# Graph attention and a two-expert feed-forward: the copies of the expert weights change engine

## The chip, the cores and the metric

One core of a Trainium2 chip runs the kernel. Its engines are TensorE (PE; its weight loads are shown as PEld), VectorE (DVE), ScalarE (ACT), GpSimd (POOL) and SyncE (SP), each with an instruction queue of its own that it works through in order; they wait for each other by semaphores. The metric is the device time of one execution in microseconds (us), lower is better. The kernel before has a median of 445.74 us over three runs.

## The reference

The input is 64 graphs of 128 nodes with 128 features each. A graph stage adds attention over each graph's neighbours; its output is normalised and goes through a feed-forward with 8 experts, of which each node uses its best two:

```
x = x + gnn(layernorm(x), adj)
x = x + ffn(layernorm(x))

# ffn, for each of the 8192 nodes
probs = softmax(x @ gate_w + gate_b)          # 8 experts
top2_vals, top2_idx = top_k(probs, 2)         # their weights, not scaled to 1
for e in range(8):
    h = gelu(x @ W1[e] + b1[e])               # 128 -> 256
    out += cw[:, e] * (h @ W2[e] + b2[e])     # 256 -> 128
```

Everything is fp32.

## The kernel before, in words

The program has two stages. The graph stage works through 32 pairs of graphs and takes more than half of the time. In it each node finds its two experts, and its row is scattered to a place in device memory (`slots`) that belongs to its pair of experts. A short plan follows. It cuts the nodes into tiles of 128 that share one pair of experts and writes a table `desc`: for each tile, where its rows start, and one word with the offsets of both experts' weights.

The expert stage, whose first transposes show at about 260 us, walks 82 tiles. For tile t:

- SyncE brings the 128 rows into `rin` (a ring in `held`), four tiles ahead.
- VectorE normalises them into `nx` (L1299), three tiles ahead, and notes where they go back (`goes_to`, L1301).
- TensorE transposes `nx` into PSUM (L596), ScalarE copies that to `xT` (L768), both two tiles ahead.
- TensorE multiplies `xT` with the first weights of the two experts, the stationary operand being `w1_t` (L578, in the helper `hidden`): expert a into one bank (shown as `quad`), expert b into another (`bank`).
- ScalarE applies the gelu with the bias `b1_T` (L778), two instructions for each expert.
- TensorE multiplies with the second weights (L585, `back`), one tile later.
- VectorE adds it all: `ra` and `rb` (L1283) are the row plus the weighted `b2` of both experts, `rc` and `ro` (L1287) add the weighted results, two tiles later.
- GpSimd scatters `ro` to the output (L890).

`w1_t` is there because the stationary operand of a matmul is read at a fixed place, while the experts of a tile are known only at run time. So the [128, 256] block of each of the two experts is copied from `w1_sb`, at an offset held in a register, into `w1_t`, a ring of four tiles (`RW`). In the kernel before VectorE does this (`stage_w1`, L1275 to L1280), one tile ahead, behind `rb` of tile t. `expert_offsets` (L321) loads the word from `desc` into registers; each engine that needs offsets does it for itself, once a tile.

The order of each engine's work is the order of the code in its `step2`, which is unrolled for all 82 tiles. `tile_after(eng, name, t)` makes an engine wait until the semaphore of that name has counted tile t. The steps start at t = -3 (`AHEAD`), in which only the parts that run ahead do anything. A second walk, for plans with more than 82 tiles, stands behind a branch and isn't run here.

Of the kernel before, what the change touches and what calls it, by code (L numbers as in the profile page):

```python
# [5 lines left out]
def graph_block_kernel(  # L6
# [36 lines left out]
    ACT = mybir.ActivationFunctionType  # L43
    AX = mybir.AxisListType
    ds = bass.ds
# [4 lines left out]
    HID = w1.shape[2]  # L50
# [27 lines left out]
    with ctx:  # L78
# [37 lines left out]
        w1_sb = sb("w1_sb", [D, E * HID])  # L116
# [81 lines left out]
        R2, RO, RIN, RW = 4, 8, 16, 4  # L198
        w1_t = sb("w1_t", [D, RW, 2, HID])
        rin = held[:, 0:RIN * ROW].rearrange("p (t c) -> p t c", c=ROW)  # L200
        goes_to = sb("goes_to", [P, RIN, 1], i32)
        nx = sb("nx", [P, R2, D])
        xT = sb("xT", [D, R2, P])
        hT = sb("hT", [P, R2, 2 * KC, P])
        ra = sb("ra", [P, R2, D])
        rb = sb("rb", [P, R2, D])
        rc = sb("rc", [P, R2, D])
        ro = sb("ro", [P, RO, D])
# [30 lines left out]
        R = {n: sem("r_" + n) for n in batch_names}  # L239
        s_ve = sem("s_ve")  # L240
        s_scat = sem("s_scat")
        names2 = "to wt nx T1 xT L1a L1b hTa hTb L2 ra rb rc ro".split()
        Q = {n: sem("q_" + n) for n in names2}
        q_in = [sem(f"q_in{r}") for r in range(RIN)]
        q_out = [sem(f"q_out{r}") for r in range(RO)]
# [31 lines left out]
        def tile_after(eng, name, t):  # L277

            eng.wait_ge(Q[name], t + 1)
# [21 lines left out]
        AHEAD, BEHIND = 3, 2  # L301
# [91 lines left out]
        def _(pe):  # L393
# [181 lines left out]
            def hidden(t, j, bank_j, name):  # L575

                for c in range(KC):
                    last = mm(bank_j[:, c * P:(c + 1) * P], w1_t[:, t % RW, j, c * P:(c + 1) * P], xT[:, t % R2, :],  # L578
                              start=True, stop=True)
                last.then_inc(Q[name], 1)  # L580
# [8 lines left out]
            def step2(t, span):  # L589
                if t + 2 in span:  # L590

                    u = t + 2
                    if u >= 2:
                        tile_after(pe, "xT", u - 2)
                    tile_after(pe, "nx", u)
                    nc.tensor.transpose(bank[u % 2][:, 0:P], nx[:, u % R2, :], ident[:, :]).then_inc(Q["T1"], 1)  # L596
                if t in span:

                    offsets[t] = expert_offsets(pe, t)
                    tile_after(pe, "xT", t)  # L600
                    tile_after(pe, "wt", t)
                    if t >= 2:
                        tile_after(pe, "hTa", t - 2)
                    hidden(t, 0, bank[2 + t % 2], "L1a")
                    if t >= 2:
                        tile_after(pe, "hTb", t - 2)
                    hidden(t, 1, bank[4 + t % 2], "L1b")
                if t - 1 in span:

                    u = t - 1  # L610
                    if u >= 2:
                        tile_after(pe, "ro", u - 2)
                    tile_after(pe, "hTa", u)
                    back(u, 0)
                    tile_after(pe, "hTb", u)
                    back(u, 1).then_inc(Q["L2"], 1)
# [9 lines left out]
        def _(act):  # L626
            fn = nc.scalar.activation
# [130 lines left out]
            act.wait_ge(s_desc, 1)  # L758
            experts = {}

            def step2(t, span):
                if t + 2 in span:

                    u = t + 2
                    if u >= R2:
                        tile_after(act, "L1b", u - R2)
                    tile_after(act, "T1", u)
                    fn(xT[:, u % R2, :], bank[u % 2][:, 0:P], ACT.Copy).then_inc(Q["xT"], 1)  # L768
                if t in span:

                    if t == span.start:
                        experts[t] = expert_offsets(act, t)
                    if t >= R2:
                        tile_after(act, "L2", t - R2)
                    for j, (bank_j, has_hidden, has_gelu) in enumerate(((bank[2 + t % 2], "L1a", "hTa"), (bank[4 + t % 2], "L1b", "hTb"))):
                        tile_after(act, has_hidden, t)
                        for c in range(KC):
                            last = fn(hT[:, t % R2, j * KC + c, :], bank_j[:, c * P:(c + 1) * P], ACT.Gelu,  # L778
                                      bias=b1_T[:, ds(experts[t][j] + c, 1)])
                        last.then_inc(Q[has_gelu], 1)  # L780
                if t + 1 in span and t in span:
                    experts[t + 1] = expert_offsets(act, t + 1)

            def walk(span):
                for t in steps(span):
# [116 lines left out]
        def _(dve):  # L902
            v = nc.vector
# [368 lines left out]
            experts = {}  # L1272


            def stage_w1(t):  # L1275
                if t >= RW:
                    tile_after(dve, "L1b", t - RW)
                for j, e in enumerate(experts[t]):
                    last = v.tensor_copy(w1_t[:, t % RW, j, :], w1_sb[:, ds(e, HID)])  # L1279
                last.then_inc(Q["wt"], 1)  # L1280

            def add_b2(u, j, dst, prior, name):
                v.scalar_tensor_tensor(dst[:, u % R2, :], b2_bc[:, ds(experts[u][j], D)], rin[:, u % RIN, C_WA + j:C_WA + j + 1],  # L1283
                                       prior, ALU.mult, ALU.add).then_inc(Q[name], 1)
# [5 lines left out]
            def step2(t, span):  # L1290
# [11 lines left out]
                                    unused[:, u:u + 1], ALU.bitwise_or).then_inc(Q["to"], 1)  # L1302
                if t == span.start:
                    experts[t] = expert_offsets(dve, t)
                    stage_w1(t)
                if t in span:

                    add_b2(t, 0, ra, rin[:, t % RIN, 0:D], "ra")
# [7 lines left out]
                    add_b2(t, 1, rb, ra[:, t % R2, :], "rb")  # L1316
                if t + 1 in span and t in span:
                    experts[t + 1] = expert_offsets(dve, t + 1)
                    stage_w1(t + 1)
                if u in span:  # L1320
                    if u >= RO:

# [35 lines left out]
```

## Time and profile before

| | |
|---|---|
| timed runs | 445.34, 445.74, 446.15 us (median 445.74) |
| profiled execution | 444.83 us, of which 443.1 us are the span from its first to its last instruction |
| TensorE busy | 395.9 us (89%) |
| VectorE busy | 377.2 us (85%) |
| ScalarE busy | 307.1 us (69%) |
| GpSimd busy | 277.6 us (63%) |
| weight copies on VectorE (L1279) | 164 instructions, 41.3 us |
| gelus on ScalarE (L778) | 328 instructions, 51.6 + 51.4 us |
| chain that ended last | PE 36%, issue 4%, POOL 4%, DVE 3% of the span |

Busy time counts an engine as busy while any of its instructions is under way. Instructions overlap on all engines: the next one starts before the last has ended. So the sum of durations says more than the time that they take, and what one more instruction costs is better read from the distance between two starts. The ends of matmuls are modelled, and TensorE can be called busy through a short wait. Work of an engine's own sequencer (register loads, register arithmetic, waits) does not count as busy; idle time that nothing else explains is named "issue".

### The profile page before, as it was taken

What the parts mean: (1) busy time and instruction counts of PE and PEld (TensorE: products, weight loads), DVE (VectorE), ACT (ScalarE), POOL (GpSimd) and SP (SyncE); (2) the same over time, 40 slices, a digit from 0 to 9 for tenths busy, and PEclk for the clock granted to TensorE, in tenths of its full rate; (3) what the DMA queues carried; (4) which work ended last, traced back from release to release, by engine and by line L of the source; (5) the groups of instructions that cost most, each with busy time, mean ns of one, the idle gap of its engine ahead of it and who ended that gap; (6) DMA issues with size and microseconds to landing.
All of it is one profiled execution on the core that took longest, in us unless ns stands there. A gap on an engine that the chain in (4) does not pass through costs nothing. (4 is left out here: it accounts for less than half of the span.)

```text
span 443.1 us, 16057 instructions
## 1 busy us (share of the span) xinstructions
PE 395.9 (89%) x4179; PEld 332.8 (75%) x4179; DVE 377.2 (85%) x1892; ACT 307.1 (69%) x1118; POOL 277.6 (63%) x288
## 2 busy tenths in 40 slices
PE   4899999999999999999963249999999999999990
PEld 3577777777777777777642139999999999999980
DVE  2567899999999999999977747999989999998980
ACT  2777898888888888888733126767667676767750
POOL 5544566888888888888877702545555554545551
PEclk9999999999999999999975558999999999999996
DMA  4610923551221210000000122222222212221000
GB/s 122 158 49 28 232 66 118 163 117 53 69 69 51 68 58 27 23 20 29 21 25 34 57 71 61 67 63 60 61 67 69 74 52 72 70 63 47 18 25 5
DMA packets 43709, 28.84 MB, mean 65 GB/s; under 512 B 7720, under 2 KB 41012, under 8 KB 43617
## 3 DMA queue, kind: packets, MB, share of 16 engines
q1 hardware_dynamic: 38656, 19.09, 16.6%
q0 software_dynamic: 4672, 8.67, 5.9%
q8 instruction: 39, 0.64, 0.6%
q14 instruction: 54, 0.43, 0.3%
q10 hardware_dynamic: 288, 0.00, 0.0%
HBM read 17.07 MB, written 11.85 MB: 65 GB/s over the span
## 5 line engine op out<-in xcount | busy, mean ns | idle before, releaser
L890 POOL DMA_INDIRECT out_dram<-ro,goes_to x82 | 88.4, 1078 | 91.0 <-DVE goes_to L1301 86.8
L854 POOL TENSOR_TENSOR pw<-ve,neg_half 128x14 f32<-128x14 f32 (+4 forms) x40 | 88.3, 2208 | 6.2 <-POOL ve L847 3.4
L585 PE MATMUL bank<-w_sb,hT 128*128 x656 | 87.5, 277 | 0.0
L585 PEld LDWEIGHTS bank<-w_sb,hT 128*128 128x128 f32 x656 | 80.7, 194 | 0.1
L778 ACT ACTIVATE hT<-quad,b_T 128x128 f32<-128x128 f32 x164 | 51.6, 365 | 39.7 <-PE quad L578 39.6
L874 POOL DMA_INDIRECT slots<-rows,slot x64 | 64.8, 1013 | 17.3 <-issue 16.7
L578 PE MATMUL quad<-xT,w_t 128*128 128x128 f32 x328 | 56.4, 295 | 2.2 <-DVE w_t L1279 1.3
L1279 DVE COPY w_t<-w_sb 128x256 f32 x164 | 41.3, 293 | 13.3 <-issue 11.7
L778 ACT ACTIVATE hT<-bank,b_T 128x128 f32<-128x128 f32 x164 | 51.4, 373 | 0.4 <-PE bank L578 0.4
L578 PEld LDWEIGHTS quad<-xT,w_t 128*128 128x128 f32 x328 | 43.8, 194 | 10.0 <-issue 2.2
L578 PE MATMUL bank<-xT,w_t 128*128 128x128 f32 x328 | 50.9, 279 | 0.0
L955 DVE TENSOR_TENSOR held<-att,quad 128x512 f32<-128x512 f32 x64 | 42.6, 679 | 7.5 <-ACT att L687 7.5
L578 PEld LDWEIGHTS bank<-xT,w_t 128*128 128x128 f32 x328 | 44.1, 195 | 0.0
L768 ACT ACTIVATE xT<-quad 128x128 f32<-128x128 f32 x82 | 22.8, 278 | 28.4 <-PE quad L596 28.3
L862 POOL TENSOR_TENSOR xb<-xin,lnb_bc 128x256 f32<-128x256 f32 x32 | 23.4, 731 | 17.0 <-DVE rows L1035 15.8
L1299 DVE TENSOR_SCALAR nx<-held 128x128 f32<-128x128 f32 x82 | 27.6, 337 | 4.3 <-DMA held<-slots 4.2
L1287 DVE SCALAR_TENSOR_TENSOR rc<-bank,held,rb 128x128 f32<-128x128 f32 x82 | 28.2, 343 | 3.1 <-PE bank L585 3.0
L466 PE MATMUL quad<-q_leak,kl 32*128 32x128 f32 x512 | 29.0, 296 | 0.0
L1287 DVE SCALAR_TENSOR_TENSOR ro<-bank,held,rc 128x128 f32<-128x128 f32 x82 | 28.2, 344 | 0.5
L1283 DVE SCALAR_TENSOR_TENSOR rb<-b_bc,held,ra 128x128 f32<-128x128 f32 x82 | 28.0, 342 | 0.5 <-issue 0.2
L1283 DVE SCALAR_TENSOR_TENSOR ra<-b_bc,held 128x128 f32<-128x128 f32 x82 | 28.2, 344 | 0.0
L519 PE MATMUL bank<-gatewc,rT 128*128 128x137 f32 x128 | 22.4, 300 | 5.6 <-ACT lgs L727 5.6
(172 smaller groups left out, 1015.0 us busy)
## 6 DMA issues: line engine op xcount, KB each, us to landing
held<-slots SPq DMA_DIRECT2D x82, 68.0 KB, 1.9
xin<-in_x_dram SPq DMA_DIRECT2D x32, 128.0 KB, 2.7
adjin<-in_adj_dram SPq DMA_DIRECT2D x32, 128.0 KB, 2.3
slots<-filler SPq DMA_DIRECT2D x1, 1904.0 KB, 8.7
out_dram<-ro,goes_to POOLq DMA_INDIRECT x82, 2.4
w_sb<-in_L_ffn_W_dram SPq DMA_DIRECT2D x1, 1024.0 KB
slots<-rows,slot POOLq DMA_INDIRECT x64, 2.4
b_bc<-in_L_ffn_b_dram SPq DMA_DIRECT2D x1, 512.0 KB
```

The costliest lines, as they stand in the source:

```text
L466: last = mm(quad[:, h, g * N:(g + 1) * N], kl[rng, j % 3, g, :], q[rng, j % 3, g, :], start=(part == 0), stop=(part == 1), skip_group_chec ...
L578: last = mm(bank_j[:, c * P:(c + 1) * P], w1_t[:, t % RW, j, c * P:(c + 1) * P], xT[:, t % R2, :], start=True, stop=True)
L585: last = mm(bank[6 + u % 2][:, j * D:(j + 1) * D], hT[:, u % R2, j * KC + c, :], w2f[:, ds(offsets[u][j] + c * D, D)], start=(c == 0), sto ...
L778: last = fn(hT[:, t % R2, j * KC + c, :], bank_j[:, c * P:(c + 1) * P], ACT.Gelu, bias=b1_T[:, ds(experts[t][j] + c, 1)])
L854: gp.tensor_tensor(pw[:, s % PR, lo:hi], ve[:, s % VR, lo:hi], neg_half[:, lo:hi], ALU.pow).then_inc(S["pw"], 1)
L874: gp.indirect_dma_start(out=slots, out_offset=bass.IndirectOffsetOnAxis(ap=slot[:, g:g + 1], axis=0), in_=rows[:, g, :], in_offset=None, b ...
L890: gp.indirect_dma_start(out=out_rows, out_offset=bass.IndirectOffsetOnAxis(ap=goes_to[:, u % RIN, :].bitcast(u32), axis=0), in_=ro[:, u % ...
L955: v.tensor_tensor(adjhT[:, j % 4, two, :, :].rearrange("p h g n -> p h (g n)"), att[:, j % 2, two, :, :].rearrange("p h g n -> p h (g n)") ...
L1279: last = v.tensor_copy(w1_t[:, t % RW, j, :], w1_sb[:, ds(e, HID)])
L1283: v.scalar_tensor_tensor(dst[:, u % R2, :], b2_bc[:, ds(experts[u][j], D)], rin[:, u % RIN, C_WA + j:C_WA + j + 1], prior, ALU.mult, ALU.a ...
L1287: v.scalar_tensor_tensor(dst, bank[6 + u % 2][:, j * D:(j + 1) * D], rin[:, u % RIN, C_WA + j:C_WA + j + 1], prior, ALU.mult, ALU.add).the ...
L1299: v.tensor_scalar(nx[:, u % R2, :], row[:, 0:D], row[:, C_MEAN:C_MEAN + 1], row[:, C_RSTD:C_RSTD + 1], ALU.subtract, ALU.mult).then_inc(Q[ ...
```

## The change

The two weight copies of a tile move from VectorE to ScalarE. They become activations with the function Copy, in a `stage_w1` of ScalarE's. In ScalarE's step t they stand behind the gelus of tile t and copy the weights of tile t + 2; the offsets of tile t + 2 are loaded just before, where those of t + 1 were loaded. The copies of the first two tiles stand at the very start of its walk (t = -3). Each of the two copies now counts a semaphore of its own (`wta`, `wtb`), and TensorE waits for the second just before the matmuls of the second expert.

```diff
-        names2 = "to wt nx T1 xT L1a L1b hTa hTb L2 ra rb rc ro".split()
+        names2 = "to wta wtb nx T1 xT L1a L1b hTa hTb L2 ra rb rc ro".split()
...
                     tile_after(pe, "xT", t)
-                    tile_after(pe, "wt", t)
+                    tile_after(pe, "wta", t)
                     if t >= 2:
                         tile_after(pe, "hTa", t - 2)
                     hidden(t, 0, bank[2 + t % 2], "L1a")
+                    tile_after(pe, "wtb", t)
...
+            def stage_w1(t):
+                if t >= RW:
+                    tile_after(act, "L1b", t - RW)
+                for j, has_w1 in enumerate(("wta", "wtb")):
+                    fn(w1_t[:, t % RW, j, :], w1_sb[:, ds(experts[t][j], HID)], ACT.Copy).then_inc(Q[has_w1], 1)
+
             def step2(t, span):
+                if t == span.start - AHEAD:
+                    for w in range(span.start, min(span.start + 2, span.stop)):
+                        experts[w] = expert_offsets(act, w)
+                        stage_w1(w)
...
-                    if t == span.start:
-                        experts[t] = expert_offsets(act, t)
...
-                if t + 1 in span and t in span:
-                    experts[t + 1] = expert_offsets(act, t + 1)
+                if t + 2 in span and t in span:
+                    experts[t + 2] = expert_offsets(act, t + 2)
+                    stage_w1(t + 2)
...
-            def stage_w1(t):
-                if t >= RW:
-                    tile_after(dve, "L1b", t - RW)
-                for j, e in enumerate(experts[t]):
-                    last = v.tensor_copy(w1_t[:, t % RW, j, :], w1_sb[:, ds(e, HID)])
-                last.then_inc(Q["wt"], 1)
...
                 if t == span.start:
                     experts[t] = expert_offsets(dve, t)
-                    stage_w1(t)
...
                 if t + 1 in span and t in span:
                     experts[t + 1] = expert_offsets(dve, t + 1)
-                    stage_w1(t + 1)
```

ScalarE's queue in the steady part, before: one tile, from its `xT` (written for tile t + 2) through the four gelus to the offset load and the next `xT`. `w_t` in these lists and in the profile is `w1_t`, `b_T` is `b1_T`; TENSOR_LOAD is the load of the word with the offsets, REGISTER_ALU and ISA are register arithmetic.

```order
L768 ACTIVATE xT<-quad 128x128 [waits q_T1,q_L1b]
L778 REGISTER_ALU [waits q_L1a,q_L2]
L778 ISA
L778 ACTIVATE hT<-quad,b_T 128x128
L778 ISA
L778 ACTIVATE hT<-quad,b_T 128x128
L778 ISA [waits q_L1b]
L778 ACTIVATE hT<-bank,b_T 128x128
L778 ISA
L778 ACTIVATE hT<-bank,b_T 128x128
L323 TENSOR_LOAD desc
L768 ACTIVATE xT<-quad 128x128 [waits q_T1,q_L1b]
```

The same piece of ScalarE's queue now, from the second expert's gelus on (L787 are the gelus, L779 is `xT`):

```order
L787 REGISTER_ALU [waits q_L1b]
L787 ACTIVATE hT<-bank,b_T 128x128
L787 ISA
L787 ACTIVATE hT<-bank,b_T 128x128
L323 TENSOR_LOAD desc
L766 REGISTER_ALU [waits q_L1b]
L766 ISA
L766 ACTIVATE w_t<-w_sb 128x256
L766 ISA
L766 ACTIVATE w_t<-w_sb 128x256
L779 ACTIVATE xT<-quad 128x128 [waits q_T1,q_L1b]
```

Between the last gelu of a tile and the next `xT` there now stand two copies, with register work and a wait for L1b of the tile that had the ring's place before.

VectorE's queue in the steady part, before, from `ra` of a tile to the next `nx`:

```order
L1283 SCALAR_TENSOR_TENSOR ra<-b_bc,held 128x128
L1287 SCALAR_TENSOR_TENSOR rc<-bank,held,rb 128x128 [waits q_L2,q_rb]
L1283 REGISTER_ALU [waits q_ra]
L1283 SCALAR_TENSOR_TENSOR rb<-b_bc,held,ra 128x128
L323 TENSOR_LOAD desc
L1279 REGISTER_ALU [waits q_L1b]
L1279 ISA
L1279 COPY w_t<-w_sb 128x256
L1279 ISA
L1279 COPY w_t<-w_sb 128x256
L1287 SCALAR_TENSOR_TENSOR ro<-bank,held,rc 128x128 [waits q_rc]
L1299 TENSOR_SCALAR nx<-held 128x128 [waits q_in7,q_T1]
```

VectorE's queue at the same place now (L1286 are `ra` and `rb`, L1290 `rc` and `ro`, L1302 is `nx`):

```order
L1286 SCALAR_TENSOR_TENSOR ra<-b_bc,held 128x128
L1290 SCALAR_TENSOR_TENSOR rc<-bank,held,rb 128x128 [waits q_L2,q_rb]
L1286 ISA [waits q_ra]
L1286 SCALAR_TENSOR_TENSOR rb<-b_bc,held,ra 128x128
L323 TENSOR_LOAD desc
L1290 SCALAR_TENSOR_TENSOR ro<-bank,held,rc 128x128 [waits q_rc]
L1302 TENSOR_SCALAR nx<-held 128x128 [waits q_in7,q_T1]
```

Both copies are gone from between the load and `ro`; the load itself stays, since `ra` and `rb` of the next tile need the offsets.

## Rows read from the trace of the kernel before

**Rows 1.** Stretches: busy us of PE, PEld, DVE, ACT, POOL; PEclk, DMA, GB/s.

```profile
261.00:268.00 7.00, 5.70 (x27) 5.51 (x27) 4.12 (x17) 2.95 (x10) 0.00 (x0) 0.50 0.38 91
276.00:422.00 146.00, 145.13 (x1221) 138.01 (x1221) 133.90 (x574) 101.77 (x358) 77.89 (x72) 1.00 0.22 60
```

**Rows 2.** Timeline, TensorE, early: start, duration, engine, line, [idle before <-releaser].

```profile
270.00 0.27 PE L596 MATMUL quad<-ident,nx 128*128 128x128 f32 x1
270.11 0.61 PE L578 MATMUL quad<-xT,w_t 128*128 128x128 f32 x4
...
273.79 0.27 PE L596 MATMUL quad<-ident,nx 128*128 128x128 f32 x1
```

**Rows 3.** Timeline, three engines, one step of the steady part.

```profile
340.79 0.35 DVE L1287 SCALAR_TENSOR_TENSOR ro<-bank,held,rc 128x128 f32<-128x128 f32 x1
...
340.82 0.27 PE L596 MATMUL quad<-ident,nx 128*128 128x128 f32 x1
...
340.97 0.68 PE L578 MATMUL quad<-xT,w_t 128*128 128x128 f32 x4
...
341.19 0.28 ACT L768 ACTIVATE xT<-quad 128x128 f32<-128x128 f32 x1 [0.16 <-PE quad L596]
...
341.63 0.35 DVE L1287 SCALAR_TENSOR_TENSOR rc<-bank,held,rb 128x128 f32<-128x128 f32 x1
...
341.89 0.34 DVE L1283 SCALAR_TENSOR_TENSOR rb<-b_bc,held,ra 128x128 f32<-128x128 f32 x1
341.90 0.63 ACT L778 ACTIVATE hT<-quad,b_T 128x128 f32<-128x128 f32 x2 [0.43 <-PE quad L578]
341.94 1.06 PE L585 MATMUL bank<-w_sb,hT 128*128 x8
...
342.39 0.49 DVE L1279 COPY w_t<-w_sb 128x256 f32 x2 [0.15 <-issue]
342.42 0.63 ACT L778 ACTIVATE hT<-bank,b_T 128x128 f32<-128x128 f32 x2
...
342.80 0.34 DVE L1287 SCALAR_TENSOR_TENSOR ro<-bank,held,rc 128x128 f32<-128x128 f32 x1
...
342.95 0.52 PEld L578 LDWEIGHTS quad<-xT,w_t 128*128 128x128 f32 x4
```

**Rows 4.** Timeline, VectorE, the second copy of a longer step.

```profile
328.48 0.29 DVE L1279 COPY w_t<-w_sb 128x256 f32 x1 [0.22 <-issue]
```

**Rows 5.** Timeline, TensorE: the fifth transpose of the stage, and the last.

```profile
267.98 0.39 PE L596 MATMUL quad<-ident,nx 128*128 128x128 f32 x1
...
424.48 0.27 PE L596 MATMUL quad<-ident,nx 128*128 128x128 f32 x1
```

**Rows 6.** ScalarE's groups: shapes, count, busy us, mean ns of one, idle before.

```profile
L643 ACT ACTIVATE nrm<-xin,pw 128x128 f32<-128x128 f32 x64 | 23.0, 426 | 4.0 <-POOL pw L854 4.0
L768 ACT ACTIVATE xT<-quad 128x128 f32<-128x128 f32 x82 | 22.8, 278 | 28.4 <-PE quad L596 28.3
...
L694 ACT ACTIVATE degT<-quad 128x256 f32<-128x256 f32 x32 | 12.3, 384 | 10.0 <-PE quad L475 8.4
```

**Rows 7.** Timeline, ScalarE, graph stage: copies that follow each other without idle time.

```profile
122.53 0.72 ACT L643 ACTIVATE nrm<-xin,pw 128x128 f32<-128x128 f32 x2
...
126.13 0.37 ACT L658 ACTIVATE q_leak<-bank 128x256 f32<-128x256 f32 x1
126.40 0.38 ACT L659 ACTIVATE q_rest<-bank 128x256 f32<-128x256 f32 x1
```

**Rows 8.** Timeline, TensorE, start of the expert stage.

```profile
260.77 0.45 PE L596 MATMUL quad<-ident,nx 128*128 128x128 f32 x1 [0.30 <-DVE nx L1299]
262.52 1.19 PE L578 MATMUL quad<-xT,w_t 128*128 128x128 f32 x4 [1.30 <-DVE w_t L1279]
```

**Rows 9.** The offset load, by engine: count, duration ns min/median/max, first and last start.

```profile
L323 PEldq TENSOR_LOAD <-desc x82: 295/302/490, 260.8 to 427.2; - x82
...
L323 ACTq TENSOR_LOAD <-desc x82: 273/276/473, 261.3 to 427.8; - x82
```

## The prediction

> **What bounds the kernel now.** I read the stretches first: the busy time of each engine over the steady part of the expert stage, 276 to 422 us [rows 1]. TensorE is busy 145.13 of 146.00 us at the full clock, VectorE 133.90, ScalarE 101.77, GpSimd 77.89. That looks like a kernel bound by TensorE, and the chain of waits names TensorE too. But busy time of overlapping matmuls doesn't show small gaps, so next I read the distance between steps in the timeline. A step of TensorE is one transpose (L596), four matmuls at L578 and four at L585 (two records each for the matmuls in fp32). Early in the stage, the transposes stand at 270.00 and 273.79 with one between them: 1.895 us a step, with L578 0.11 us behind the transpose [rows 2]. At 340 us the same work takes 2.01 us a step, and L578 comes 0.15 us behind its transpose [rows 3]. TensorE is called fully busy in both. So it has 0.12 us a step to give, and something else sets 2.01.
>
> That something is VectorE. Between two of its `ro` rows, 340.79 and 342.80, lies the same 2.01 us [rows 3]. The only idle time named in its shown work is 0.15 us "issue" in front of the two weight copies (L1279): the copies need an expert's offset that the engine's own sequencer has just loaded. The copies end at 342.39 + 0.49 = 342.88, and TensorE's weight load for that tile follows at 342.95 [rows 3]. TensorE waits for the copy, and the copy stands in VectorE's full queue. The early stretch ran faster because VectorE still had a lead there, from TensorE's slow start of the stage. Some steps are longer still, because VectorE loses time inside the pair of copies (0.22 us "issue" at 328.48) [rows 4].
>
> From the fifth transpose (267.98, tile 4) to the last of the 82 (424.48, tile 81) lie 77 steps in 156.50 us, 2.032 each [rows 5].
>
> **The change, part by part.**
>
> *VectorE loses both copies.* In the order its load still stands behind `rb`, but `ro` follows it directly. From the first copy's start to `ro` are 342.80 - 342.39 = 0.41 us, so VectorE's step falls to about 1.60 us [rows 3]. That is 0.3 us under TensorE's, enough to hide its hiccups. VectorE is then early nearly everywhere and waits for L585's result. What is late next is either TensorE (1.895) or ScalarE, which takes the copies.
>
> *ScalarE gains two copies of 128x256 a tile, in its one queue between the last gelu and the next tile's `xT`.* I add up start-to-start distances, because its instructions overlap. Four gelus: the first pair starts at 341.90, the second at 342.42 without idle time between, so 0.52 a pair and 1.04 in all [rows 3]. One copy out of PSUM of 128x256: 126.13 to 126.40, 0.27 [rows 7]. `xT` is half as wide: `degT` (256 wide) lasts 384 ns and `xT` 278, so 128 columns are worth 0.106 us and `xT` steps on by about 0.16 [rows 6, 7]. The new copy reads SBUF, which no 256-wide copy on this engine does. From below it costs as a PSUM copy, 0.27. From above it costs as `nrm`, which reads SBUF but also a scale from memory: two take 0.72 and one lasts 0.426, so one steps on by 0.29; with 0.106 for 128 more columns that is 0.40 [rows 6, 7]. In between: `nrm` steps on 0.29 and a gelu, with a pointer operand too but from PSUM, 0.26, so SBUF is worth 0.03 to 0.04, and the copy 0.31. I take 0.31, since the scalar operand is the only part of `nrm` that the copy lacks.
>
> The copies also stand behind a load of the offset, now of tile t + 2. The load itself was there before and takes ScalarE 276 ns [rows 9]; new is that an instruction right behind it needs it. On VectorE, `rb` to first copy is 0.50 us instead of the 0.26 from `rc` to `rb`, so such a load costs at most 0.24 when exposed [rows 3]. On ScalarE it is sent while the second pair of gelus, 0.52 us of work, is being executed; it is ready as the engine comes free. So 0 to 0.24, and I take 0, by the gelus that hide it.
>
> Sum for ScalarE: 1.04 + 2 x 0.31 + 0.16 = 1.82 us. Low end 1.04 + 0.54 + 0.16 = 1.74; high end 1.04 + 0.80 + 0.16 + 0.24 = 2.24. Taken at 1.82 it is under TensorE's 1.895, by little. The idle time that pays for it is what ScalarE has now: 0.16 before `xT` and 0.43 before the first gelu of every tile [rows 3].
>
> *Does the queue delay anyone?* Behind the copies stand `xT` of tile t + 3 and its gelus. `xT` is asked for two steps later, so a delay of 0.3 us there is free. Gelus: the second pair ends at 342.42 + 0.63 = 343.05, and TensorE reads them in the next step's L585, at 341.94 + 2.01 = 343.95 [rows 3]; 0.9 us of cover. The copies for t + 2 end about a step before TensorE asks. The wait for L1b of t - 2 is long satisfied, and the one more wait on TensorE (`wtb`) is for a copy of the same age. All cost nothing while ScalarE's step is below 1.895; without that cover each hundredth above costs 77 x 0.01 = 0.8 us.
>
> *Gain of the steady part:* 156.50 - 77 x 1.895 = 156.50 - 145.92 = 10.6 us.
>
> *The start of the stage.* TensorE's third transpose starts at 260.77, and then it waits 1.30 us for the first weight copy, until 262.52 [rows 8]. That copy was in VectorE's queue behind four tiles of `nx`. ScalarE now copies tiles 0 and 1 as soon as the plan is there, while it has nothing else to do, so only TensorE's own offset load is left (at most 490 ns [rows 9]) and some register work: a start near 261.5, 1.0 us earlier. TensorE runs at half clock here (granted 0.50 from 261 to 268, which is 1.2 of 2.4 GHz), and the first transpose that is shorter, 0.39 us, starts at 267.98 [rows 1, 5]. If the rise comes 1.0 us earlier with the work, the gain is 1.0; if it stays at its time, the earlier 1.0 us is done at half speed and 0.5 is left; if it comes earlier by more, each us of half clock saves 0.5. I take 1.0, from 0.5 to 2.
>
> *The end* is unchanged: the steps after the last transpose hold no transpose and run at TensorE's pace already.
>
> Sum: 10.6 + 1.0 = 11.6 us. The profiled execution took 444.83 us, so 433.2 against it. The three timed runs have a median of 445.74, 0.9 above it; against that the forecast is 434.1 us.
>
> **The rivals.**
>
> *ScalarE becomes the bound, but a mild one.* If the copy costs the 0.40 of the upper bound with the load hidden, ScalarE's step is 1.04 + 0.80 + 0.16 = 2.00; if the copy is 0.31 and half of the load shows, 1.94. The gain of the steady part is then 77 x (2.032 - 2.00) = 2.5 to 77 x (2.032 - 1.94) = 7.1, and with the start 3.5 to 8.1: 442.2 to 437.6 us, 440 in the middle. For it: 1.82 leaves only 0.075. Against it: it needs a scalar operand's cost where there is none, or a load that 0.52 us of gelus don't cover. The Trainium skill, "ScalarE: Activation LUTs", section "What ACT_TABLE_LOAD costs", says that an activation takes 186 ns plus 0.833 a column, 93 more for a pointer operand, and overlaps its neighbour by 93; an estimate from that page is 4 x 0.294 + 2 x 0.306 + 0.200 = 1.99 a step, and 441 us. The trace disagrees where it can be seen: a gelu steps on by 0.26 [rows 3], not 0.294; the page's price for the copy is near mine.
>
> *ScalarE becomes a worse bound than VectorE was: slower.* Place: between the last gelu and the next `xT`. Both ends high, a copy of 0.40 and the load exposed at 0.24, give 2.24 a step: 77 x (2.24 - 2.032) = 16.0, less 1.0 at the start, 460.7 us. It decides from 2.05 a step on, where the start no longer pays for it. For it: the same load does show in VectorE's queue at every tile. Against: there `rb` has to wait for `ra` before it can be sent, so nothing is queued to cover the load; on ScalarE the gelus are.
>
> *Nothing but the start is gained.* The early 1.895 is no lasting pace, and something besides VectorE holds 2.01: 445.74 - 1.0 = 444.7. For it: only two such steps are shown. Against: GpSimd is busy half of the stretch [rows 1], and the 2.01 matches VectorE's queue to the hundredth.
>
> **How the numbers follow.** Forecast 0.70, mild bound 0.14, slower 0.11, nothing but the start 0.05. The likeliest time is 434.1; its own range is 432.2 (clock up earlier) to 437 (a ScalarE step up to 1.93). The range must leave out at most 2 in 10: it reaches over most of the mild bound, 432.0 to 440.5. About 0.2%, 0.9 us, is what a measurement here can tell from no change. Faster by more: 0.70 + 0.14 = 0.84; within: 0.05; slower: 0.11.
>
> **What would show it.** Right: transposes 1.90 apart from 270 to 412 us, without the longer steps; VectorE idle before `rc`, waiting for L585; ScalarE nearly without idle time, a copy stepping on by about 0.31; the first L578 near 261.5. Wrong: ScalarE without any idle time and steps above 1.9 (copy or load dearer); a gap named "issue" in front of its first copy; TensorE waiting for `hT` or `w1_t`; steps still at 2.01 with VectorE waiting.

## The result, and the profile after

The changed kernel takes 434.54 us (median of four runs, 433.36 to 435.17); the kernel before takes 445.54 beside it (444.72 to 446.15). The ratio is 0.975, with an interval of 0.972 to 0.978: faster, by 11.0 us. The forecast was 434.1.

The profiled execution took 433.36 us, with a span of 431.5. Against the profiled execution before (444.83, span 443.1) that is 11.6 us less span, and it can be split at two transposes. Here is TensorE's timeline of after at the fifth transpose of the stage and at the last, the answer to [rows 5]:

```profile
266.30 0.27 PE L596 MATMUL quad<-ident,nx 128*128 128x128 f32 x1
...
412.28 0.27 PE L596 MATMUL quad<-ident,nx 128*128 128x128 f32 x1
```

Between them lie 77 steps in 145.98 us, 1.896 each; before it was 156.50 us. So the steady part gave 10.52 us. The fifth transpose itself comes 267.98 - 266.30 = 1.68 us earlier. From the last transpose to the end of the span it takes 431.5 - 412.28 = 19.2 us, before 443.1 - 424.48 = 18.6, so 0.6 was given back there. 10.52 + 1.68 - 0.6 = 11.6. The 0.6 lies behind GpSimd's last store, which is followed by 9.6 us to the end of the span, before by 8.9.

One step of the steady part, three engines, the answer to [rows 3]; L766 are the copies, L779 is `xT`, L787 are the gelus, L1290 on VectorE is `rc`:

```profile
340.24 0.27 PE L596 MATMUL quad<-ident,nx 128*128 128x128 f32 x1
...
340.26 0.74 ACT L766 ACTIVATE w_t<-w_sb 128x256 f32 x2
340.35 0.61 PE L578 MATMUL quad<-xT,w_t 128*128 128x128 f32 x4
...
340.51 0.35 DVE L1290 SCALAR_TENSOR_TENSOR rc<-bank,held,rb 128x128 f32<-128x128 f32 x1 [0.34 <-PE bank L585]
...
340.88 0.29 ACT L779 ACTIVATE xT<-quad 128x128 f32<-128x128 f32 x1
...
341.14 0.63 ACT L787 ACTIVATE hT<-quad,b_T 128x128 f32<-128x128 f32 x2
...
341.66 0.63 ACT L787 ACTIVATE hT<-bank,b_T 128x128 f32<-128x128 f32 x2
...
342.14 0.27 PE L596 MATMUL quad<-ident,nx 128*128 128x128 f32 x1
...
342.16 0.74 ACT L766 ACTIVATE w_t<-w_sb 128x256 f32 x2
```

The transposes stand 1.90 apart, and L578 follows each by 0.11 us, as it did early in the stage before [rows 2]. No wait is shown on ScalarE any more: before, it waited 0.16 us ahead of `xT` and 0.43 ahead of the gelus. From the pair of copies to `xT` are 0.62 us (0.31 a copy), from `xT` to the gelus 0.26 (0.10 more than `xT` itself steps on by, so a little waiting is left there), and 0.52 and 0.50 for the two pairs of gelus. VectorE now waits for L585's result, where before only the 0.15 us "issue" ahead of the copies showed. The stretches (busy PE, PEld, DVE, ACT, POOL, granted clock, DMA share, GB/s), the answer to [rows 1], and the row of VectorE's waits from 276 to 412 us (us in total, times, longest):

```profile
261.00:268.00 7.00, 6.77 (x42) 6.51 (x43) 4.25 (x17) 5.17 (x19) 0.00 (x0) 0.68 0.32 83
276.00:412.00 136.00, 136.00 (x1222) 136.00 (x1221) 111.03 (x430) 135.51 (x504) 70.05 (x72) 1.00 0.23 63
```

```profile
DVE rc L1290 <- PE bank L585: 23.5, 68, 0.7
```

By busy time TensorE and ScalarE are both full (136.00 and 135.51 of 136.00). That doesn't tell which of them binds; the distance of the steps does, since it is TensorE's own 1.895 throughout. The start of the stage, the answer to [rows 8]:

```profile
255.90 1.35 ACT L766 ACTIVATE w_t<-w_sb 128x256 f32 x4 [10.67 <-DVE desc L1274]
...
261.55 1.19 PE L578 MATMUL quad<-xT,w_t 128*128 128x128 f32 x4 [0.23 <-issue]
```

ScalarE copies both first tiles' blocks by 257.3, and TensorE's first L578 comes at 261.55 instead of 262.52, without a wait for the copy. The profiled executions of this document reach the expert stage at times up to 1.6 us apart, so starts in different runs are best counted from the plan's first matmul (L565). Here it is in the kernel before, and then in the changed kernel:

```profile
253.03 1.44 PE L565 MATMUL bank<-ident,tinfo 128*1 128x128 f32 x6 [4.95 <-DVE tinfo L1259]
```

```profile
253.11 1.44 PE L565 MATMUL bank<-ident,tinfo 128*1 128x128 f32 x6 [4.94 <-DVE tinfo L1269]
```

Counted so, the first L578 comes after 8.44 us instead of 9.49, and the fifth transpose after 13.19 instead of 14.95.

### The profile page after: what moved, and what is told of

It is laid out like the page before. It is cut to its first block and busy times, and to the rows that moved or that the text cites. A ratio compares the mean times of both kernels' runs of the same rounds, so it can differ in the third digit from the quotient of the medians.

```text
span 431.5 us, 16137 instructions
## 1 busy us (share of the span) xinstructions
PE 385.4 (89%) x4179; PEld 329.7 (76%) x4179; DVE 349.4 (81%) x1728; ACT 346.0 (80%) x1282; POOL 269.0 (62%) x288
## 5 line engine op out<-in xcount | busy, mean ns | idle before, releaser
L900 POOL DMA_INDIRECT out_dram<-ro,goes_to x82 | 79.9, 974 | 87.2 <-DVE goes_to L1304 82.0
L585 PE MATMUL bank<-w_sb,hT 128*128 x656 | 86.7, 275 | 0.0
L585 PEld LDWEIGHTS bank<-w_sb,hT 128*128 128x128 f32 x656 | 80.1, 192 | 0.0
L766 ACT ACTIVATE w_t<-w_sb 128x256 f32 x164 | 60.6, 432 | 11.2 <-DVE desc L1274 10.7
L787 ACT ACTIVATE hT<-quad,b_T 128x128 f32<-128x128 f32 x164 | 51.6, 367 | 2.0 <-PE quad L578 1.9
L1290 DVE SCALAR_TENSOR_TENSOR rc<-bank,held,rb 128x128 f32<-128x128 f32 x82 | 28.7, 350 | 29.4 <-PE bank L585 29.3
L787 ACT ACTIVATE hT<-bank,b_T 128x128 f32<-128x128 f32 x164 | 51.8, 376 | 0.2 <-PE bank L578 0.2
L578 PE MATMUL quad<-xT,w_t 128*128 128x128 f32 x328 | 51.1, 279 | 0.2 <-issue 0.2
L578 PE MATMUL bank<-xT,w_t 128*128 128x128 f32 x328 | 50.9, 279 | 0.0
L578 PEld LDWEIGHTS quad<-xT,w_t 128*128 128x128 f32 x328 | 43.9, 195 | 0.5 <-issue 0.5
L578 PEld LDWEIGHTS bank<-xT,w_t 128*128 128x128 f32 x328 | 44.1, 195 | 0.0
L1302 DVE TENSOR_SCALAR nx<-held 128x128 f32<-128x128 f32 x82 | 27.9, 341 | 4.9 <-DMA held<-slots 4.2
L1290 DVE SCALAR_TENSOR_TENSOR ro<-bank,held,rc 128x128 f32<-128x128 f32 x82 | 28.8, 351 | 1.5 <-issue 0.4
L1286 DVE SCALAR_TENSOR_TENSOR ra<-b_bc,held 128x128 f32<-128x128 f32 x82 | 28.3, 345 | 0.4 <-issue 0.4
L1286 DVE SCALAR_TENSOR_TENSOR rb<-b_bc,held,ra 128x128 f32<-128x128 f32 x82 | 28.1, 342 | 0.6 <-DVE ra L1286 0.4
L596 PE MATMUL quad<-ident,nx 128*128 128x128 f32 x82 | 23.1, 281 | 4.7 <-DVE nx L1302 4.7
```

What stands on the lines that cost most here:

```text
L585: last = mm(bank[6 + u % 2][:, j * D:(j + 1) * D], hT[:, u % R2, j * KC + c, :], w2f[:, ds(offsets[u][j] + c * D, D)], start=(c == 0), sto ...
L766: fn(w1_t[:, t % RW, j, :], w1_sb[:, ds(experts[t][j], HID)], ACT.Copy).then_inc(Q[has_w1], 1)
L900: gp.indirect_dma_start(out=out_rows, out_offset=bass.IndirectOffsetOnAxis(ap=goes_to[:, u % RIN, :].bitcast(u32), axis=0), in_=ro[:, u % ...
L1290: v.scalar_tensor_tensor(dst, bank[6 + u % 2][:, j * D:(j + 1) * D], rin[:, u % RIN, C_WA + j:C_WA + j + 1], prior, ALU.mult, ALU.add).the ...
L1302: v.tensor_scalar(nx[:, u % R2, :], row[:, 0:D], row[:, C_MEAN:C_MEAN + 1], row[:, C_RSTD:C_RSTD + 1], ALU.subtract, ALU.mult).then_inc(Q[ ...
```

## The experiments

The theory: VectorE's full queue held the steps at 2.03, and taking 0.41 us a tile out of it leaves TensorE as the bound, with ScalarE close behind. The first three runs part this from the other thing that the change brings, the lead of two tiles.

**VectorE copies as before, but two tiles ahead.** The lead, the early first copies and the two semaphores of the change, on the old engine (shortened).

```
             def step2(t, span):       # VectorE
+                if t == span.start - AHEAD:
+                    ... expert_offsets(dve, w); stage_w1(w)   # tiles 0 and 1
...
+                if t + 2 in span and t in span:
+                    experts[t + 2] = expert_offsets(dve, t + 2)
+                    stage_w1(t + 2)                           # v.tensor_copy
```

> VectorE makes both copies again, but with all else of the change: two tiles ahead, the first two tiles' copies before the first nx, a semaphore for each copy. My theory (VectorE's full queue sets the step): the step of TensorE stays near 2.01 us with the longer ones, and only the earlier start is gained, 1.5 to 2 us: 443.5 to 444 us. Rival (the lead of two tiles and the two semaphores are what gains): 434.5 us, as the changed kernel.

Measured: 445.78 us (444.46 to 447.09), ratio 1.0024, interval 1.0003 to 1.0045. The lead alone gains nothing. Its transposes and copies in the steady part, and its stretch from 276 to 400 us:

```profile
341.40 0.27 PE L596 MATMUL quad<-ident,nx 128*128 128x128 f32 x1
341.45 0.49 DVE L1279 COPY w_t<-w_sb 128x256 f32 x2 [0.16 <-issue]
...
341.86 0.34 DVE L1286 SCALAR_TENSOR_TENSOR ro<-bank,held,rc 128x128 f32<-128x128 f32 x1
...
343.43 0.27 PE L596 MATMUL quad<-ident,nx 128*128 128x128 f32 x1
```

```profile
276.00:400.00 124.00, 123.06 (x1034) 120.01 (x1033) 113.37 (x484) 86.21 (x304) 65.73 (x61) 1.00 0.23 64
```

The first seven steps take 1.896; then the lead is used up and they take 2.03, as before. The copies cost VectorE the same 0.41 us to `ro`, with the load of the offset exposed. I had expected some gain from the start, and the median shows none. In the profiled execution (444.46 us) the fifth transpose did come earlier: 12.4 us after the plan's first matmul (266.98 against 254.54), where before it took 267.98 - 253.03 = 14.95. Of these 2.5 us, 1.5 went because the plan itself came later in that execution, 0.3 in the steps, (423.80 - 266.98) / 77 = 2.037, and 0.3 behind the last transpose (18.9 us to the end of the span, before 18.6); 0.4 is left. Why the other executions took another 1.3 to 2.6 us is not settled.

**ScalarE copies, but one tile ahead.** The engine without the lead.

```
-                    for w in range(span.start, min(span.start + 2, span.stop)):
+                    for w in range(span.start, min(span.start + 1, span.stop)):
...
-                if t + 2 in span and t in span:
-                    experts[t + 2] = expert_offsets(act, t + 2)
-                    stage_w1(t + 2)
+                if t + 1 in span and t in span:
+                    experts[t + 1] = expert_offsets(act, t + 1)
+                    stage_w1(t + 1)
```

> ScalarE copies as in the change, but one tile ahead: in step t the weights of t + 1. My theory: the lead is needed on this engine, because the copies stand behind the gelus of tile t, which wait for TensorE's first half of tile t, and the next first half waits for the copies: L578 to gelus 0.8, four gelus 1.0, two copies up to their end 0.7, so a step of about 2.6 us and 434.5 + 77 x 0.7 = 488 us. Rival (only the engine matters): 434.5 us.

Measured: 479.83 us (478.43 and 481.23), ratio 1.079 (1.076 to 1.082), with most steps at 2.41 us. The loop can be read from one turn of its timeline:

```profile
340.44 0.74 ACT L766 ACTIVATE w_t<-w_sb 128x256 f32 x2
340.93 0.52 PEld L578 LDWEIGHTS quad<-xT,w_t 128*128 128x128 f32 x4 [0.49 <-issue]
...
341.83 0.63 ACT L787 ACTIVATE hT<-quad,b_T 128x128 f32<-128x128 f32 x2 [0.49 <-PE quad L578]
...
342.35 0.63 ACT L787 ACTIVATE hT<-bank,b_T 128x128 f32<-128x128 f32 x2
...
342.85 0.73 ACT L766 ACTIVATE w_t<-w_sb 128x256 f32 x2
```

From the copies to TensorE's weight load 0.49, from there to the gelus 0.90, the gelus to the next copies 1.02: 2.41 us. Each engine waits once a turn, by 0.49 us: ScalarE for L578's result, TensorE for the copy (the row calls it "issue", but the first copy ends at 340.44 + 0.43, and the load follows). The mechanism was the expected one. The step came out smaller than my 2.6, because TensorE starts after the first of the two copies and not after the second. So the lead is no gain by itself, but ScalarE can't have the copies without it.

**One block on each engine.** ScalarE copies the first expert's block two ahead, VectorE the second expert's one ahead, at its old place.

```
 # ScalarE, stage_w1
-                for j, has_w1 in enumerate(("wta", "wtb")):
-                    fn(w1_t[:, t % RW, j, :], w1_sb[:, ds(experts[t][j], HID)], ACT.Copy)...
+                fn(w1_t[:, t % RW, 0, :], w1_sb[:, ds(experts[t][0], HID)], ACT.Copy)... "wta"
 # VectorE, stage_w1, called at the old places
+                v.tensor_copy(w1_t[:, t % RW, 1, :], w1_sb[:, ds(experts[t][1], HID)])... "wtb"
```

> Expert a's block is copied by ScalarE as in the change, expert b's by VectorE at its old place, one tile ahead. My theory (TensorE's own 1.895 us is the step now, VectorE 2.01 - 0.21 = 1.80 and ScalarE 1.77 - 0.31 = 1.46 both below it): 434 to 435.5 us, the same as the changed kernel within a little at the start. Rival (ScalarE, shown without idle time in the changed kernel, holds the step up): faster than the changed kernel by some us.

Measured: 435.39 us (433.31 to 435.83), ratio 0.978 (0.976 to 0.980): the changed kernel's time within the ranges, with steps of 1.896. Half of the copies off VectorE is already enough, as its step predicts (2.01 less about 0.2 is under 1.895). Its stretch shows TensorE without idle time and the other two with some: ScalarE waits for L578's result in 59 steps, 14.8 us in all, and VectorE's `rc` starts 0.46 us behind `ra` (340.01 and 340.47) where it was 0.26 before. Its start shows TensorE waiting for the late second block:

```profile
276.00:400.00 124.00, 124.00 (x1115) 124.00 (x1114) 113.88 (x458) 107.90 (x393) 64.75 (x66) 1.00 0.25 69
```

```profile
263.29 1.23 PE L578 MATMUL bank<-xT,w_t 128*128 128x128 f32 x4 [0.72 <-DVE w_t L1286]
```

Its fifth transpose stands at 267.93, 15.0 us after the plan's first matmul, 1.8 us later than in the changed kernel's first profile and 1.1 later than in its second (below).

**How far ScalarE is from being the bound.** A third copy behind the two, read by nobody, 8 columns wide in one kernel and 128 in the other.

```
                     fn(w1_t[:, t % RW, j, :], w1_sb[:, ds(experts[t][j], HID)], ACT.Copy)...
+                fn(nrm[...][:, 0:8], w1_sb[:, 0:8], ACT.Copy)        # or 0:128
```

> The changed kernel with a third copy of only 8 columns a tile on ScalarE into a tile that nobody reads (with 128 columns the step came to 2.01 us); such a short one steps on by about 0.10 us. My theory (ScalarE needs 1.77 us a tile by its starts, about 1.81 by its ends, so some 0.09 to 0.12 are free under TensorE's 1.895): step 1.87 to 1.91, 434 to 436 us. Rival (no room is left on ScalarE in the changed kernel): 1.995 a step, 77 x 0.10 = 7.7 more, 442 us.

> The changed kernel with a third copy of 128 columns a tile on ScalarE into a tile that nobody reads, behind the two copies; one such steps on by 0.306 - 0.107 = 0.20 us. My theory (ScalarE's queue adds up to 4 x 0.25 + 2 x 0.306 + 0.157 = 1.77 us, 0.12 under TensorE's step, and above that it sets the step): 1.97 us a step, 77 x 0.075 = 5.8 us more, 440.3 us. Rival 1 (ScalarE has plenty of room): 434.5 us. Rival 2 (ScalarE is already the bound at 1.895, since it shows no idle time): 77 x 0.20 = 15.4 more, 450 us.

Measured: 434.42 us (433.06 to 435.42) with 8 columns, ratio 0.975 (0.970 to 0.980); and 442.56 us (441.94 to 443.2) with 128, ratio 0.995 (0.994 to 0.997). The small copy, 0.10 from start to start, costs nothing that can be measured, but it is at the edge: three of its steps are 1.96 to 2.01 long, (414.01 - 267.73) / 77 = 1.900. The large one adds 0.20 and makes the step (421.45 - 267.94) / 77 = 1.994. I had expected 1.77 + 0.20 = 1.97 and 440.3 us. What I missed can be seen in ScalarE's durations. Two steps of this kernel, one at the start of the stage and one in the middle (L767 is the third copy, L780 `xT`, L788 the gelus), and then `w_t`'s row in the groups from 276 to 400 us (busy us, mean ns of one, idle before) of this kernel, and below it the changed kernel's:

```profile
265.72 0.72 ACT L766 ACTIVATE w_t<-w_sb 128x256 f32 x2
266.35 0.29 ACT L767 ACTIVATE nrm<-w_sb 128x128 f32<-128x128 f32 x1
266.55 0.26 ACT L780 ACTIVATE xT<-quad 128x128 f32<-128x128 f32 x1
...
342.03 1.22 ACT L780 ACTIVATE xT<-quad 128x128 f32<-128x128 f32 x1
342.19 1.58 ACT L788 ACTIVATE hT<-quad,b_T 128x128 f32<-128x128 f32 x2
...
344.00 1.26 ACT L780 ACTIVATE xT<-quad 128x128 f32<-128x128 f32 x1
```

```profile
L766 ACT ACTIVATE w_t<-w_sb 128x256 f32 x126 | 94.6, 1194 | 0.0
```

```profile
L766 ACT ACTIVATE w_t<-w_sb 128x256 f32 x132 | 49.0, 434 | 0.3
```

The same copy lasts 0.43 us in one kernel and 1.19 in the other. From 276 us on, the `xT` rows start every 1.97 us, but each lasts 0.04 longer than the one before (0.38, 0.42, 0.46, ...), until they reach about 1.3 (with one pause, 2.29 us between starts at 316, after which the records are shorter by 0.3); from there on, starts 2.0 to 2.1 apart are mixed in. So the ends go on at 1.97 + 0.04 = 2.01 a step, and the starts run ahead of them as far as they can. TensorE's steps follow: the first ten behind the fifth transpose still take 1.895, the other 67 take 2.01 in the mean. An engine that never waits is slower than the sum of its starts says, here by 0.04 us a step of eight instructions.

**Half of the second product left out.** The matmuls on the second half of each expert's 256 hidden units (L585) are not made, so the output lacks that half. Of L585's eight records a step (1.06 us) four are left (0.61), so TensorE's step is 0.45 shorter, and what comes next as a bound shows.

```
-                for c in range(KC):
-                    last = mm(bank[6 + u % 2][:, j * D:(j + 1) * D], hT[:, u % R2, j * KC + c, :],
-                              w2f[:, ds(offsets[u][j] + c * D, D)], start=(c == 0), stop=(c == KC - 1))
-                return last
+                return mm(bank[6 + u % 2][:, j * D:(j + 1) * D], hT[:, u % R2, j * KC, :],
+                          w2f[:, ds(offsets[u][j], D)], start=True, stop=True)
```

> The changed kernel with the second half of each expert's 256 hidden units left out of the second product, so two matmuls (four records) a tile fewer on TensorE at L585. My theory (in the changed kernel TensorE's own work is the step, 17 records x 0.1115 = 1.895, and ScalarE stands close behind it): TensorE would need 13 x 0.1115 = 1.45, and the step falls only to ScalarE's 1.77 to 1.81: 77 x 0.085 to 0.125 = 6.5 to 9.6 less, and about 1 less at the end: 424 to 427 us. Rival 1 (ScalarE has plenty of room): 434.5 - 77 x 0.445 = 400 us. Rival 2 (something else than TensorE holds 1.895): 433 to 434.5 us.

Measured: 424.72 us (424.45 to 426.96), ratio 0.956 (0.951 to 0.961). Its stretch from 276 to 400 us, its largest wait of TensorE there, and one such wait in the timeline (L777 is `xT` here):

```profile
276.00:400.00 124.00, 117.55 (x890) 102.90 (x890) 105.79 (x411) 124.00 (x483) 66.64 (x69) 1.00 0.25 68
```

```profile
PEld quad L578 <- ACT xT L777: 17.9, 56, 0.4
```

```profile
340.57 0.99 ACT L777 ACTIVATE xT<-quad 128x128 f32<-128x128 f32 x1
...
341.64 0.52 PEld L578 LDWEIGHTS quad<-xT,w_t 128*128 128x128 f32 x4 [0.33 <-ACT xT L777]
```

Now TensorE waits for `xT`, in 56 of some 69 steps, and ScalarE is the engine without idle time. The step is 1.81. ScalarE's starts in most steps add up to 1.77, and 0.04 more is what the ends take. The wait also shows that the late ends are real: the weight load comes 0.08 us after `xT`'s recorded end (340.57 + 0.99 = 341.56), 1.07 after its start.

**The first copies late.** The copies for tiles 0 and 1 move from ScalarE's idle time ahead of the stage to the first step, behind `xT` of tile 2.

```
-                if t == span.start - AHEAD:
+                if t == span.start:                    # now behind xT
                     for w in range(span.start, min(span.start + 2, span.stop)):
                         experts[w] = expert_offsets(act, w)
                         stage_w1(w)
```

> The changed kernel, but ScalarE makes the copies of tiles 0 and 1 only in its step 0, behind xT of tile 2, instead of at the very start. My theory (the changed kernel gained 1 to 2 us by the first copies being early): the first L578 goes back to about 262.4 us, the fifth transpose to about 268, the steady step stays at 1.895: 435.5 to 436.5 us. Rival (the start gains nothing that lasts): the same as the changed kernel, 434.5 us.

Measured: 436.09 us (434.57 to 436.88), ratio 0.980 (0.976 to 0.984); the changed kernel measured again in the last pair below has 434.36 on another chip. The copies of this kernel, and TensorE's wait:

```profile
262.05 1.36 ACT L766 ACTIVATE w_t<-w_sb 128x256 f32 x4 [0.40 <-issue]
...
262.61 1.19 PE L578 MATMUL quad<-xT,w_t 128*128 128x128 f32 x4 [1.27 <-ACT w_t L766]
```

The wait of before is back (1.27 us, before 1.30 [rows 8]), with the steady part unchanged at 1.896. The first L578 comes 9.51 us after the plan's first matmul: the kernel before has 9.49, the changed kernel 8.44 and 8.48 in its two profiles. So the early copies bring the first product forward by 1.05 us. How much of that lasts can be read against the changed kernel's first profile, since the granted clock rises at the same time in both, at 265.5 us, 12.4 us behind the plan's first matmul. The fifth transpose comes 13.76 us after the plan's first matmul here and 13.19 there. So in this pair of profiles, with the clock unchanged, the early copies are worth 0.57 us, about half of what they bring forward. I had expected the fifth transpose at about 268; it stands at 266.86, because the clock did not rise later with the later work. The medians are 1.7 us apart (436.09 and 434.36), and that can't be put down to the copies: of the 1.6 us that this profile's span is longer than the changed kernel's first, 1.0 lies behind GpSimd's last store.

**TensorE's clock at the start.** In all of these, the first tiles run at half clock. Matmuls that nobody reads fill TensorE's idle time ahead of the stage: ten behind the plan in one kernel; fourteen, and two behind each of the first two transposes, in the other. With the second runs the changed kernel once more, on the same chip.

```
+            for _ in range(10):            # second kernel: 14 here,
+                mm(bank[5][:, 256:256 + P], ones_sq[:, :], ident[:, :], start=True, stop=True)
...
+                    if u in (0, 1):        # second kernel only, behind T1
+                        keep_busy(2)
```

> The changed kernel with ten matmuls that nobody reads on TensorE between the plan and the first transpose, where it stands idle for 4 us. My theory (the first tiles of the stage run at half clock because TensorE was idle before, which leaves about 2 us to gain): the matmuls at L578 of tile 0 run at 0.11 us a record from the start, the fifth transpose comes about 2 us earlier: 432.5 us. Rival (the clock falls again between the first transposes, or rises no earlier): 434.5 us; if the ten matmuls last beyond the first nx, up to 0.5 us more.

> As the run with ten idle matmuls, in which the clock rose at about 258 us and fell again at 264 after TensorE had stood idle from 259 to 261 and between the first transposes: now fourteen of them before the first transpose, and two each behind the first and the second. My theory (the fall came from those idle times): the first tiles' matmuls run at 0.11 us a record throughout, the fourth and fifth transposes stand 1.9 us apart as all others, 2 us less than the changed kernel: 432.5 us. Rival (a start earlier than the rows of the first tiles allow gains nothing, or the clock falls all the same): 434 to 434.5 us.

> The changed kernel itself, on the same chip and beside the same runs as the one with the idle matmuls, so that the two can be compared within 0.5%: 434.5 us, give or take 1. By either theory its own times don't change; the run tells how much of a difference is the chip's.

Measured: 433.82 us with ten (433.16 to 434.12; ratio 0.975, 0.971 to 0.978); 431.64 with fourteen and four (431.06 to 432.56; ratio 0.968, 0.965 to 0.972); the changed kernel 434.36 (432.48 to 435.07; ratio 0.974, 0.971 to 0.978). TensorE's timeline with ten matmuls, where the clock is lost again (L570 are the ten, L598 the transposes, L580 is the first product):

```profile
256.10 2.94 PE L570 MATMUL bank<-ident,ones_sq 128*128 128x128 f32 x20
261.03 0.30 PE L598 MATMUL quad<-ident,nx 128*128 128x128 f32 x1 [1.99 <-DVE nx L1304]
...
263.12 0.68 PE L580 MATMUL quad<-xT,w_t 128*128 128x128 f32 x4 [0.38 <-ACT xT L781]
...
264.31 1.06 PE L580 MATMUL quad<-xT,w_t 128*128 128x128 f32 x4
...
267.61 0.27 PE L598 MATMUL quad<-ident,nx 128*128 128x128 f32 x1
```

The transpose at 261.03 lasts 0.30, at full speed, and the first product's first four records, at 263.12, take 0.68. At 264.31 the same product takes 1.06 again, its time at half clock. Before that fall TensorE had had 1.99 us without work and then three transposes with gaps between them. The clock by stretches of this run:

```profile
258.50:264.00 5.50, 2.36 (x16) 1.69 (x16) 2.01 (x9) 0.90 (x4) 0.00 (x0) 1.00 0.29 75
264.10:267.00 2.90, 2.90 (x16) 2.90 (x15) 2.06 (x8) 2.90 (x12) 0.00 (x0) 0.50 0.34 85
```

It is granted 1.00 (2.4 GHz) up to 264 us and 0.50 (1.2 GHz) behind. So the 432.5 us that I had expected did not come; the rival's case, a clock that falls again, did. With the gaps filled (L572 are the unread matmuls, L602 the transposes):

```profile
256.49 5.17 PE L572 MATMUL bank<-ident,ones_sq 128*128 128x128 f32 x28
...
264.44 0.27 PE L602 MATMUL quad<-ident,nx 128*128 128x128 f32 x1
...
266.34 0.27 PE L602 MATMUL quad<-ident,nx 128*128 128x128 f32 x1
```

```profile
261.00:268.00 7.00, 6.59 (x57) 6.27 (x57) 4.49 (x20) 4.54 (x18) 0.00 (x0) 1.00 0.34 85
```

Now the clock is at 1.00 over the whole start, and the fourth and fifth transposes are already 1.895 apart. The fifth comes 11.8 us after the plan's first matmul, against 13.2 in the changed kernel's first profile and 13.9 in its second. In the second the two stand here:

```profile
253.38 1.44 PE L565 MATMUL bank<-ident,tinfo 128*1 128x128 f32 x6 [4.93 <-DVE tinfo L1269]
...
267.32 0.40 PE L596 MATMUL quad<-ident,nx 128*128 128x128 f32 x1
```

This version beats both kernels: 2.7 us (0.6%) under the changed one by the medians, and its slowest run is 0.1 above the other's fastest. The two kernels differ both in the matmuls ahead of the stage and in those between the transposes, so which of the filled gaps kept the clock up is not separated. Its first L578 comes later, 8.95 us after the plan's first matmul (changed kernel 8.44 and 8.48). The extra matmuls explain little of that: SyncE's first load of the rows starts 4.39 us after the plan's first matmul here, 3.78 in both profiles of the changed kernel. That start varies without such matmuls too (4.21 in the run with half of the second product); why, no run shows.

## Why the prediction was right

- **VectorE's queue was the bound.** Right, and shown from three sides: taking the copies away (1.896 a step), taking half of them away (1.896), and leaving them with a longer lead (2.03).
- **TensorE's floor of 1.895.** Right: all steps are 1.895 or 1.896. The longer steps of before [rows 4] are gone too, since VectorE, 0.3 us early, catches up. The steady part gave 10.52 us, forecast 10.6.
- **ScalarE's step of 1.82.** Right in size. The pieces were 0.31 for the copy (0.31 measured), 1.04 for four gelus (1.00 to 1.02) and 0.16 for `xT` (0.16 where the gelus don't wait). The starts add up to 1.77 and what it can keep up is 1.81, by the run with half of the second product and by the ones with a third copy. The room is thus 0.085 us a step.
- **The load of the offset behind the gelus: 0.** Right here: ScalarE's idle time ahead of the copies is 0.3 us in all over 124 us. On VectorE it stays exposed (0.16 in the first experiment).
- **The mild ScalarE bound.** The Trainium skill, "ScalarE: Activation LUTs", section "What ACT_TABLE_LOAD costs", has figures that put a copy of 256 columns at 0.306 us, an estimate that the trace bears out (0.31), and a gelu at 0.294, where the trace has 0.25 to 0.26. The 1.99 a step worked out from the Trainium skill's figures didn't come. The two conditions that the rows gave this rival aren't there either: a copy of 0.40, or half of the load exposed.
- **ScalarE as a worse bound, and a gain of the start alone.** Neither came. A bound of ScalarE and TensorE together exists one edit away: with a lead of one tile the kernel is 35 us slower than before.
- **The start: 1.0 us, from 0.5 to 2.** The mechanism came: the wait for the first copy is gone, the first L578 came where forecast (261.55), 1.05 us earlier counted from the plan's first matmul, and late copies put it back. The size, 1.0, is right within its range, but by luck, since it hangs on the clock. At the fifth transpose the first profile shows 1.68 us, 1.76 counted from the plan's first matmul (14.95 - 13.19); the second profile of the same kernel shows 1.0 (14.95 - 13.94). The clock rose 12.4 and 14.2 us behind the plan's first matmul in these two, before 15.2. I took it that the rise comes earlier with the work. The run with late copies speaks against that: its work came 1.05 us later and its clock rose at the same time, which leaves 0.57, the prediction's second case (0.5). The rest of the gain at the start is when the clock rose in the execution at hand, and what sets that no run shows.
- **The end unchanged.** Right for the work: the last store ends 9.65 us behind the last transpose, before 9.75. The 0.6 us lost lies wholly behind GpSimd's last store: 9.6 us instead of 8.9. The same stretch is 9.2 in the changed kernel's second profile, 10.6 with the first copies late and 8.8 with the gaps filled, so it varies with the execution; why, no run shows.

In the first profile the errors at the start (0.7 more) and at the end (0.6 less) have opposite signs. That the total of 11.6 us came out to the tenth there is luck; that the steady part came within 0.1 us is not.

## What to carry to other kernels

Two engines that both look full are told apart by the distance between steps: compare a stretch where one had a lead with a stretch where it had none. Before work is moved to an engine with idle time, add up the starts on that engine and add a little (0.04 us a step here) for the ends, and see whether its consumers have the lead to let the new work wait in the queue. A start at half clock is worth a look of its own: filling TensorE's idle time ahead of the stage and between its first transposes gave 2.7 us more, as much as 0.035 us in each of the 77 steps. Whether the copies are needed at all, that is, whether TensorE could load its weights from `w1_sb` at a run-time offset, no run tried.

## What the runs showed of the hardware

- ScalarE's recorded durations are not what an instruction costs the engine. Where it never waits, the record of an `xT` grows to about 1.3 us (0.26 at the start of the stage) and that of a weight copy to 1.19 in the mean (0.43 with room), while their starts still step on by 0.16 and 0.31; a reader of the result waits for the late end.
- ScalarE in the changed kernel starts `xT` 2.15 to 2.21 us after the one before about every fifteen steps, and the next two come 1.77 to 1.78 apart. That pace after a pause is the engine's own, and the best place to read it. What the pause is, no run shows.
- With ten unread matmuls ahead of the stage, TensorE's granted clock was at 1.00 from 258.5 us and back at 0.50 from 264.1, after a pause of 1.99 us and three transposes with gaps; with matmuls in those gaps it was 1.00 from 261 to 268.
- Instructions overlap on TensorE, VectorE and ScalarE, but not everywhere: GpSimd's last scatters of the kernel before stand apart (one from 430.36 for 0.97 us, the next from 431.99).
- In two profiles of one kernel TensorE's granted clock rose from 0.50 to 1.00 at different places of the same work: at 265.5 us in the changed kernel's first profile, before its fifth transpose (266.30), and at 267.6 in its second, behind that transpose (267.32).
